# Twelve of 62 contraction items per chunk with the kernel matrix moving, summed by ScalarE's accumulated outputs

## The diff under test

In twelve items per chunk (kind `nat`; two for each of six groups of four fields, one for each half of the 256 samples) the transposed x stands in the array and four steps of the matrices move, 512 columns at a time. The result has samples in the partitions, so it is multiplied by the eight fields as they were gathered, from a new buffer `nat`, and the sum over 64 elements runs along the free axis: ScalarE copies each of the 16 pieces of 64 elements onto itself with an accumulated output, a column of `z_nat`. Once a chunk, four matmuls with the identity transpose `z_nat` and add it to `z_ps`. The other 50 items make 25 units per chunk instead of 31, and their order and the places of the transposes change with that. The first eight fields of a chunk land in `nat` instead of `landing`.

```diff
+NAT_TWOS = 4
+NAT_FIELDS = 2 * NAT_TWOS
+NAT_PLACES = {2: (1, 3), 3: (3, 6), 4: (3, 6), 5: (3, 8), 6: (3, 9), 7: (4, 11)}
...
+    for t, place in enumerate(NAT_PLACES.get(q, ())):
+        items.insert(place, ("nat", a, t))
...
-UNITS = N_ITEMS // 2
+UNITS = len(STANDARD) // 2
...
-FOUR_AT = (-10, -6, -2, 2, 10, 18, 26, 34)
+FOUR_AT = (-14, -9, -4, 2, 10, 18, 26, 34)
...
+                if is_nat(g):
+                    _, m, t = ITEMS[j]
+                    n = K_PLACE["row", m, 0]
+                    for k, x, first, final in passes:
+                        for group, rows in enumerate(halves):
+                            last = pe.matmul(t_ps[:, g % T_SLOTS, group].rearrange("p s n -> p (s n)"),
+                                             x[rows, (c * FOURS + m // 2) % X_SLOTS, m % 2, t * P:(t + 1) * P],
+                                             k[n // K_STEPS][rows, n % K_STEPS:n % K_STEPS + NAT_TWOS, :].rearrange("p s n -> p (s n)"),
+                                             start=first, stop=final)
...
+            def add_nat(c):
+                pe.wait_ge(nat_summed, (c + 1) * len(NAT))
+                for half in range(2):
+                    for t in range(TILES):
+                        last = pe.matmul(z_ps[:, half * CHUNK + t * P:half * CHUNK + (t + 1) * P], z_nat[:, t, half, :],
+                                         identity[:], start=False, stop=False, skip_group_check=True)
+                last.then_inc(nat_added, 1)
...
+            def sum_nat(g, group):
+                c, j = divmod(g, N_ITEMS)
+                _, m, t = ITEMS[j]
+                act.wait_ge(products_done, g + 1)
+                if c and j == NAT[0] and group == 0:
+                    act.wait_ge(nat_added, c)
+                for e in range(NAT_FIELDS):
+                    block, row = nat_place(m, group, e)
+                    place = product[:, g % PRODUCT_SLOTS].rearrange("p (a s) n -> p a (s n)", a=2)[:, group, e * D:(e + 1) * D]
+                    last = act.activation(place, place, ACT.Copy, accum_out=z_nat[:, t, block % 2, row:row + 1])
+                if group:
+                    last.then_inc(nat_summed, 1)
...
+                for group in range(2):
+                    if is_nat(g - 3 - group):
+                        sum_nat(g - 3 - group, group)
...
             def multiply(g):
...
-                if g >= PRODUCT_SLOTS:
-                    dve.wait_ge(summed, (g - PRODUCT_SLOTS) // 2 + 1)
+                if is_nat(g - PRODUCT_SLOTS):
+                    dve.wait_ge(nat_summed, nat_number(g - PRODUCT_SLOTS) + 1)
+                elif g >= PRODUCT_SLOTS:
+                    dve.wait_ge(summed, unit_of(g - PRODUCT_SLOTS) + 1)
...
+                if kind == "nat":
+                    out = out.rearrange("p (a s) n -> p a (s n)", a=2)
+                    t = t.rearrange("p a s n -> p a (s n)")
+                    x = nat[:, c % 2, ITEMS[j][2]].rearrange("p e d -> p (e d)").unsqueeze(1).broadcast_to([P, 2, NAT_FIELDS * D])
```

More of the change, by code:

```diff
@@ L33 @@
 XE = 4
+NAT_TWOS = 4
+NAT_FOURS = NAT_TWOS // 2
+NAT_FIELDS = 2 * NAT_TWOS
+NAT_PLACES = {2: (1, 3), 3: (3, 6), 4: (3, 6), 5: (3, 8), 6: (3, 9), 7: (4, 11)}
 ITEMS = []
@@ L38, with steps_of @@
     a, b, p = 2 * q, 2 * q + 1, q // 2
-    rows = [(("row", a, k), ("row", b, k)) for k in range(a)]
-    inner = [(("x1", p, None), ("x2", p, None))] if q % 2 else []
[L41 to L44, removed]
+    if q in NAT_PLACES:
+        rows = [(("row", b, k), ("row", b, k + 1)) for k in range(0, NAT_TWOS, 2)]
+        rows += [(("row", a, k), ("row", b, k)) for k in range(NAT_TWOS, a)]
+    else:
+        rows = [(("row", a, k), ("row", b, k)) for k in range(a)]
+    inner = [(("x1", p, None), ("x2", p, None))] if q % 2 else []
+    at = len(rows) // 2 if q == FOURS - 1 else len(rows)
+    items = [(("x3", p - 1, None), ("x3", p, None))] if q % 4 == 3 else []
+    items += rows[:at] + inner + rows[at:]
+    for t, place in enumerate(NAT_PLACES.get(q, ())):
+        items.insert(place, ("nat", a, t))
+    ITEMS += items
 N_ITEMS = len(ITEMS)
 TOTAL = CHUNKS * N_ITEMS
-NS = 2 * N_ITEMS
-UNITS = N_ITEMS // 2
+STANDARD = [j for j, item in enumerate(ITEMS) if item[0] != "nat"]
+NAT = [j for j, item in enumerate(ITEMS) if item[0] == "nat"]
+UNITS = len(STANDARD) // 2
 UNITS_PER_BLOCK = 16
 BLOCKS = -(-UNITS // UNITS_PER_BLOCK)
+def steps_of(j):
+    if ITEMS[j][0] == "nat":
+        return [("row", ITEMS[j][1], k) for k in range(NAT_TWOS)]
+    return list(ITEMS[j])
+K_ORDER = []
+for j, item in enumerate(ITEMS):
+    if item[0] != "nat":
+        K_ORDER += steps_of(j)
+    elif item[2] == 0:
+        at = len(K_ORDER) // 4 * 4
+        K_ORDER[at:at] = steps_of(j)
+K_PLACE = {step: n for n, step in enumerate(K_ORDER)}
+NS = len(K_ORDER)
+assert NS == len(K_PLACE) == 2 * len(STANDARD) + NAT_TWOS * len(NAT) // 2
 def contracted(step):
@@ L69, in last_contraction @@
 def last_contraction(q):
-    return max(j for j, item in enumerate(ITEMS) for step in item for m in contracted(step) if m // 2 == q)
+    return max(j for j in range(N_ITEMS) for step in steps_of(j) for m in contracted(step) if m // 2 == q)
 def last_factor(q):
-    return max(j for j, item in enumerate(ITEMS) for step in item for pair in factors(step) for f in pair if f // 4 == q)
+    return max(j for j in STANDARD for step in steps_of(j) for pair in factors(step) for f in pair if f // 4 == q)
 def inner_item(p):
@@ L81, in z_place, with nat_place @@
 def z_place(j, half, group, h):
-    unit = j // 2
+    n = STANDARD.index(j)
+    unit = n // 2
     return (2 * (unit // UNITS_PER_BLOCK) + half,
-            32 * (2 * (j % 2) + group) + 2 * (unit % UNITS_PER_BLOCK) + h)
+            32 * (2 * (n % 2) + group) + 2 * (unit % UNITS_PER_BLOCK) + h)
 Z_ROWS = 2 * BLOCKS
[L90 to L95, removed]
+OTHER_ROWS = [(2 * BLOCKS - 2 + half, 32 * i + r) for half in range(2) for i in range(4)
+              for r in range(2 * (UNITS % UNITS_PER_BLOCK), 32)]
+DENSE_ROWS = OTHER_ROWS[-DENSE:]
+assert len(OTHER_ROWS) == DENSE + len(NAT) * NAT_FIELDS
+def nat_place(m, group, e):
+    n = [ITEMS[j][1] for j in NAT if ITEMS[j][2] == 0].index(m)
+    return OTHER_ROWS[(2 * n + group) * NAT_FIELDS + e]
+K_PARTS = -(-NS // 8)
 K_STEPS = 16
@@ L99 @@
 LANDING = 4
+LANDED_FOURS = FOURS - NAT_FOURS
 T_SLOTS = 3
@@ L102 @@
 X_SLOTS = 4
-BATCHES = [range(u, u + 2) for u in range(0, UNITS_PER_BLOCK, 2)]
-BATCHES += [range(16, 19)] + [range(u, u + 2) for u in range(19, UNITS, 2)]
-FOUR_AT = (-10, -6, -2, 2, 10, 18, 26, 34)
+BATCHES = [range(u, min(u + 2, UNITS)) for u in range(0, UNITS, 2)]
+FOUR_AT = (-14, -9, -4, 2, 10, 18, 26, 34)
 FIRST_FOUR_AT = (-1, -1, 2, 6, 14, 18, 28, 40)
@@ L143, in xe_at, with is_nat, nat_number, unit_of @@
     return placed(XE_AT, FIRST_XE_AT, g)
+def is_nat(g):
+    return g >= 0 and ITEMS[g % N_ITEMS][0] == "nat"
+def nat_number(g):
+    c, j = divmod(g, N_ITEMS)
+    return c * len(NAT) + NAT.index(j)
+def unit_of(g):
+    c, j = divmod(g, N_ITEMS)
+    return c * UNITS + STANDARD.index(j) // 2
+def items_of_unit(u):
+    c, n = divmod(u, UNITS)
+    return [c * N_ITEMS + j for j in STANDARD[2 * n:2 * n + 2]]
 def units_at(g):
-    return [c * UNITS + u for c in range(CHUNKS) for batch in BATCHES if g == c * N_ITEMS + 2 * batch[-1] + 4
-            for u in batch]
+    return [c * UNITS + u for c in range(CHUNKS) for batch in BATCHES
+            if g == items_of_unit(c * UNITS + batch[-1])[-1] + 3 for u in batch]
 def block_of(u):
@@ L169, in last_unit, with lands, landed_four @@
     return c * UNITS + min((b + 1) * UNITS_PER_BLOCK, UNITS) - 1
+def lands(n):
+    c, q = divmod(n, FOURS)
+    return c * LANDED_FOURS + q - NAT_FOURS if q >= NAT_FOURS else None
+def landed_four(m):
+    c, q = divmod(m, LANDED_FOURS)
+    return c * FOURS + NAT_FOURS + q
 def build(nc, ids, dense_t, tables, kern, w1, b1, w2, b2, w3, out):
@@ L204, in build @@
         landing = sb("landing", [P, LANDING, TILES, 4, D], F32, pair_phase)
+        nat = sb("nat", [P, 2, TILES, NAT_FIELDS, D], F32, pair_phase)
+        z_nat = sb("z_nat", [P, TILES, 2, P], F32, pair_phase)
         product = sb("product", [P, PRODUCT_SLOTS, 4, CHUNK], F32, pair_phase)
@@ L225, in build @@
         mlp_phase.close()
-        mlp_items = -(-(2 * (4 * H1 + 4 * H2) + (WIDES + 2) * Z_ROWS * WIDE) // (2 * K_STEPS * P)) * (K_STEPS // 2)
+        mlp_steps = -(-(2 * (4 * H1 + 4 * H2) + (WIDES + 2) * Z_ROWS * WIDE) // (2 * K_STEPS * P)) * K_STEPS
+        mlp_items = 1 + max(j for j in range(N_ITEMS) for step in steps_of(j) if K_PLACE[step] < mlp_steps)
         t_ps = ctx.enter_context(nc.psum_tensor("t_ps", [P, T_SLOTS, 2, 2, CHUNK], F32))
@@ L235, in build @@
         gathered = [sem(f"gathered{s}") for s in range(LANDING)]
+        nat_gathered = [sem(f"nat_gathered{s}") for s in range(2 * NAT_FOURS)]
         transposed = sem("transposed")
@@ L242, in build @@
         summed = sem("summed")
+        nat_summed = sem("nat_summed")
```

(84 more changed lines are left out.)

## What the kernel has to compute

```python
e = jnp.stack([tbl_0[ids[:, 0]], ..., tbl_31[ids[:, 31]]], axis=1)     # 2048 x 32 x 64
row, col = np.triu_indices(32, k=1)
p, q = e[:, row], e[:, col]
z = jnp.einsum('bni,oni,bno->bn', p, kernel, q)                        # 2048 x 496, kernel 64 x 496 x 64
h = jnp.concatenate([z, dense_ctx], axis=1)
h = jnp.maximum(h @ W_top1 + b_top1, 0.0)
h = jnp.maximum(h @ W_top2 + b_top2, 0.0)
y = h @ W_top3
```

## Where the time went without the edit

| | before |
|---|---|
| time, median of 3 runs | 800.46 us (800.09 to 801.33) |
| the profiled execution | 800.42 us, span 798.6 us |
| TensorE matmul, busy | 743.7 us (93%) |
| VectorE, busy | 651.0 us (82%) |
| ScalarE, busy | 131.2 us (16%) |
| GpSimd, busy | 497.1 us (62%) |
| share of TensorE in the chain that ended last | 87% |

### Profiler output for the unedited kernel

The page is one execution under the profiler, slowest core; times in us unless marked ns, Lnnn a source line. Parts: engine busy times, 40 slices in busy tenths (PEclk is TensorE's granted clock), DMA queues, the critical chain, the costliest instruction groups (busy, mean ns, idle before and its releaser), DMA issues.

```text
span 798.6 us, 19417 instructions
## 1 busy us (share of the span) xinstructions
PE 743.7 (93%) x8496; PEld 508.5 (64%) x8496; DVE 651.0 (82%) x604; ACT 131.2 (16%) x209; POOL 497.1 (62%) x518
## 2 busy tenths in 40 slices
PE   0269999999999999999999999999999999999998
PEld 0256667666666667666666666666666666656885
DVE  3578989898998899888988898889988898896321
ACT  4321002100111011100111011101110111023642
POOL 7777777777777777776777677776777673000000
PEclk9979999999999999999999999999999999999999
DMA  7722122222222222221322131222222221430100
GB/s 241 232 67 53 42 55 69 52 54 67 55 68 54 67 49 73 55 66 26 94 54 67 23 81 45 49 67 50 70 54 65 49 68 41 135 145 15 54 0 1
DMA packets 50317, 53.34 MB, mean 67 GB/s; under 512 B 16436, under 2 KB 37428, under 8 KB 50232
## 3 DMA queue, kind: packets, MB, share of 16 engines
q0 software_dynamic: 16384, 16.81, 9.9%
q10 hardware_dynamic: 19456, 16.79, 8.1%
q1 hardware_dynamic: 14392, 18.50, 7.2%
HBM read 31.07 MB, written 4.33 MB: 44 GB/s over the span
## 4 chain that ended last, share of the span: by engine, by line
PE 87%; issue 4%; DVE 4%; POOL 3%; DMA 1%; ACT 1%; DVEq 0%
PE t_ps L385 46%; PE z_ps L396 28%; PE x_ps L367 5%; POOL landing L350 3%; DVE product L585 3%; PE t_ps L422 2%; PE t_ps L424 2%; PE t_ps L423 2%; PE t_ps L438 1%; PE t_ps L436 1%; PE t_ps L437 1%; DMA landing<-tbl,ids_sb 1%; PE z_ps L451 0%; DVE x_lo L564 0%; DMA ids_sb<-ids 0%
## 5 line engine op out<-in xcount | busy, mean ns | idle before, releaser
L350 POOL DMA_INDIRECT landing<-tbl,ids_sb x512 | 496.4, 969 | 169.5 <-issue 154.3
L585 DVE TENSOR_TENSOR product<-t_ps,xt 128x1024 f32<-128x1024 f32 x464 | 539.6, 1216 | 66.8 <-PE t_ps L385 66.8
L385 PE MATMUL t_ps<-x_hi,k_hi 64*128 64x256 f32 x1984 | 309.5, 308 | 17.0 <-DVE product L585 8.4
L385 PE MATMUL t_ps<-x_hi,k_lo 64*128 64x256 f32 x1984 | 282.5, 281 | 0.0
L385 PE MATMUL t_ps<-x_lo,k_hi 64*128 64x256 f32 x1984 | 282.0, 280 | 0.0
L385 PEld LDWEIGHTS t_ps<-x_hi,k_hi 64*128 64x128 f32 x1984 | 190.3, 188 | 94.1 <-DVE product L585 45.6
L396 PE MATMUL z_ps<-product,selector 128*32 128x512 f32 x1984 | 237.9, 598 | 0.9 <-DVE product L585 0.9
L385 PEld LDWEIGHTS t_ps<-x_hi,k_lo 64*128 64x128 f32 x1984 | 191.3, 189 | 0.0
L385 PEld LDWEIGHTS t_ps<-x_lo,k_hi 64*128 64x128 f32 x1984 | 191.0, 188 | 0.0
L467 ACT ACTIVATE xt<-x_ps 128x512 f32<-128x512 f32 x64 | 38.3, 599 | 574.8 <-PE x_ps L367 574.8
L396 PEld LDWEIGHTS z_ps<-product,selector 128*32 128x32 f32 x1984 | 52.1, 109 | 94.0 <-issue 39.2
(11 more groups left out here) (30 smaller groups left out, 156.7 us busy)
## 6 DMA issues: line engine op xcount, KB each, us to landing
landing<-tbl,ids_sb POOLq DMA_INDIRECT x512
xe<-xt ACTq DMA_DIRECT2D x128, 64.0 KB
xe<-xt ACTq DMA_DIRECT2D x64, 128.0 KB
k_raw<-kern SPq DMA_DIRECT2D x15, 512.0 KB, 4.7
z_scratch<-z_stage SPq DMA_DIRECT2D x16, 256.0 KB
z_raw<-z_scratch SPq DMA_DIRECT2D x4, 1024.0 KB, 11.5
z_scratch<-dense_t SPq DMA_DIRECT2D x64, 2.0 KB
w_raw<-w SPq DMA_DIRECT2D x1, 1024.0 KB, 5.9
```

Of the source, the lines that this page charges most:

```text
L350: pool.indirect_dma_start(out=landing[:, n % LANDING, t, a, :], out_offset=None, in_=tables[f][:, :], in_offset=bass.IndirectOffsetOnAxis( ...
L385: last = pe.matmul(t_ps[:, g % T_SLOTS, group, half, :], k[(2 * j + half) // K_STEPS][rows, (2 * j + half) % K_STEPS, :], x[rows, (c * FOU ...
L585: dve.tensor_tensor(out, t, x, op=ALU.mult).then_inc(products_done, 1)
```

## Measured

New time over old: 1.0245, so slower.

The changed kernel takes 820.45 us (818.78 to 826.06, four runs) against 800.67: a ratio of 1.0245, 95% interval 1.0187 to 1.0302. It is slower, by a quarter of what was forecast.

A forecast was written before the change was run, and what follows sets the result against it. The prediction took ScalarE as the bound: 67 us of sums, 10 of copies and 15 of issues, 92 us, about 95 per chunk with uneven places; eight chunks times 11 us more gave about 880 us, range 773 to 965.

The forecast's parts named there:

- the price of a sum: On ScalarE, each accumulating activation over 64 elements plus its readout takes 0.29 to 0.40 us, taken as 0.35: 67 us per chunk.
- TensorE's saving: In the selector sum, six units fewer save 5.8 us per chunk, leaving TensorE needing about 79 us.
- the transposing matmuls: On TensorE, four 128-column fp32 matmuls per chunk come back and cost about 0.66 us.
- The contraction: In the twelve items, six matmul pairs of 256 columns become three of 512, with no gain expected.
- ScalarE as the bound: Per chunk, sums of 67 us, about 10 of copies and 15 of transfer issues make 92 us, above TensorE's 79.
- What was said of the places: Six of twelve items stand among the first 22 places, so ScalarE cannot spread its work evenly: about 95 us per chunk.
- The path of the delay: With ScalarE late, VectorE waits for product slots, reused eight items later, and TensorE waits for VectorE; no separate size given.
- The addition: Over the whole kernel, eight chunks times 11 us more were said to give about 880 us.
- The way to the other side: Readout nearly free, about 0.2 us per field; ScalarE needs some 63 us, stays hidden: about 772 us; faster had chance 0.33.

## Review

### Why the prediction was wrong

The forecast was slower, 880 us in a range of 773 to 965. The time is 820.45, inside the range and on the side forecast, but the loss is 20 us where 80 were forecast.

The main cause of the measured loss is ScalarE: its new sums stand in one in-order queue with the issues of the 24 transfers a chunk that fill `xe` and with the takes (its copies of newly transposed fields, which VectorE needs to split them into a rounded part and a rest), and they come in stretches that ScalarE cannot keep up with, so that splits and the last sums of a chunk are late. With seven of eight sums left out the kernel took 785.05 us, 35.4 us less. With all sums made, but the `xe` transfers issued by SyncE and the small stores of the dense inputs moved behind them there, it took 788.64. With all sums made and the twelve items spread evenly over the chunk, it took 797.88. So neither the sums nor the issues are too many on the average; it is both in one stretch, 34 us without a stop in the first half of a chunk, and the `xe` issues ahead of the last sums at its end.

The step that failed is the price of a sum, and with it ScalarE as the steady bound. That the side came out right is partly luck: by the prediction's own sum, the measured price leaves ScalarE (72 us per chunk) below TensorE (79), which was its case for a faster kernel.

Point by point:

- TensorE's saving. The six units fewer were said to save 5.8 us per chunk, less 0.66 for the transposing matmuls, so that TensorE would need about 79 us. Its pieces add up to 77 to 80 us where ScalarE is out of the way (seven of eight sums left out, and half of VectorE's twelve products), against 83 before. The step held but for the transposing matmuls: they are eight records of 1.09 us, priced by a row of four.
- The contraction was said to gain nothing. An item of 512-column matmuls takes 0.70 to 0.89 us against 0.80. It held.
- The price of a sum, the step that failed. It was put at 0.29 to 0.40 us, taken as 0.35, 67 us per chunk. The readout is indeed a second instruction (ACTIVATION_READ_ACCUMULATOR) of 190 ns, about the fixed cost that was assumed. But it overlaps the activation before it and the one behind it, 0.1 us each time, and a sum takes 0.24 us, 46 us per chunk. The Trainium skill, "ScalarE: Activation LUTs", section "What ACT_TABLE_LOAD costs", gives an activation with immediate operands as 186 ns and 0.833 ns per element, and an overlap of about 93 ns between activations back to back. The trace agrees: 244 ns for 64 elements, where that makes 239 by estimate, and 0.10 us from one copy into the next (one of 0.60 us starts at 303.13, the next at 303.63).
- ScalarE as the bound, at 92 us per chunk. 46 us of sums, 10 of copies and 16 of issues are 72 us, and less than TensorE's 79. ScalarE was therefore never the steady limit, and "about 95 us per chunk" is 87.7 in the profiled execution. What was said of the places, that six of twelve items stand among the first 22 and ScalarE cannot spread this, was put at 3 us per chunk on top of the bound; it is what was left: spreading them evenly gave 22.6 us back, 2.8 per chunk.
- The path of the delay. VectorE was to wait for product slots and TensorE for VectorE. The waits for slots are the smallest part, 3.8 us of the 520 between 160 and 680 us. VectorE's splits wait 9.4 us there for takes that stand behind sums, and TensorE waits 8.0 us for the last sums of the chunks; the prediction had neither.
- The addition. Eight times 11 us on top of 800 are 888 us, not 880; against the 60 us of the miss this is little.
- The way to the other side, 772 us with ScalarE hidden. Eight times the saving of 5.1 us would be 41 us, about 759; the prediction does not say why it took 772. With a sum at 0.24 us, where that case had about 0.2, ScalarE's load was nearly that of this case, and with ScalarE hidden (seven of eight sums left out) the kernel still took 785.05. A chunk became 2.7 us shorter, not 5.1: the new order has less slack between TensorE and VectorE, whose 76 us of work per chunk stay (467.09 us in 520 before). With VectorE's twelve products halved on top, the kernel took 778.18, some 6 us less again. What holds the last 2 to 4 us per chunk between TensorE's pieces was not settled; that it is the three PSUM slots between the two engines is a guess, as another number of slots was not tried.

### What to carry to other kernels

Work moved to an engine with idle time has to fit stretch by stretch, with the transfers that the engine issues counted in: they are not in its busy time, and here they decided between 820 and 789 us. Before the move, list what stands behind it in the same queue and when that is needed. And when two engines already have 83 and 76 us of work in an 85 us chunk, taking 5 us from one gives less than 5: here it gave 2.7. Before pricing many small instructions by their fixed cost, look whether neighbours overlap on both sides.

### What was not expected of the hardware

- An accumulated output is an ACTIVATE of 244 ns and an ACTIVATION_READ_ACCUMULATOR of 190 ns, and a series of them has a step of 0.24 us for 64 elements.
- The issue of an xe transfer, 0.47 to 0.63 us as a rule, was held for up to 2.25 us in the changed kernel (1.41 before), and the sums behind it with it; what held it was not found. An issue does not wait for the sums ahead of it to end (one started at 320.96 us beside sums that ran to 322.32), but the next sum came at 326.07, behind the last issue.
- TensorE's clock fell behind the wait at the end of a chunk. The windows view of the changed kernel; its columns are the stretch and its length, busy time (instructions) of TensorE's matmuls and weight loads, VectorE, ScalarE and GpSimd, the granted clock, the DMA share and GB/s:

```profile
308.00:312.00 4.00, 1.79 (x28) 1.49 (x24) 3.55 (x4) 3.38 (x29) 2.94 (x4) 1.00 0.23 47
312.00:315.00 3.00, 2.31 (x16) 1.13 (x16) 0.00 (x0) 0.54 (x5) 2.39 (x3) 0.83 0.16 33
315.00:317.00 2.00, 2.00 (x12) 1.22 (x10) 0.00 (x0) 0.40 (x1) 1.39 (x3) 0.50 0.08 16
```

TensorE was busy for 1.79 of 4 us; behind that the granted clock was 0.83 and then 0.50, which is 1.2 of 2.4 GHz, and the matmuls that followed ran at it. In the chain, eight selector matmuls, four transposes and the first item behind the wait took 1.70, 1.05 and 1.31 us, where with one sum of eight they take 0.99, 0.59 and 0.91: 1.57 us more. So VectorE's 6.36 us in that chunk are the wait of 2.90 us, the slower clock, and the 1.87 us that stand there with one sum of eight too. Over 160 to 680 us the granted clock is 0.99 in the changed kernel, against 1.00 before. That is some 5 us of the 520 (an estimate), where six chunks grew by 19 us, so the clock is the smaller part of the loss.
